# Sums of squares by patch: three rows side by side, turned into columns by DMAs, in place of nine one-column products

## The chip, the cores and the metric

The kernel runs on one core of one Trainium2 chip. The metric is the device time of one execution in microseconds (us); lower is better. All numbers are float32, and each matrix product in float32 is two instructions on TensorE. Engines are called as the profile calls them: PE (TensorE; PEld its weight loads), DVE (VectorE), ACT (ScalarE), POOL (GpSimd), SP (SyncE).

## The reference, cut to what matters

64 images go through a tokenizer and two transformer layers of width C = 256 with 17 tokens per image. The change is in the tokenizer, in its local attention: an image is cut into 144 patches, each embedded by a convolution into 256 channels; nine patches (3 x 3) make a window, and in each window one query (from the mean of the nine) attends to the nine patches. Keys and values come from a layer norm over the 256 channels of each patch:

```python
red = grid.mean(axis=(3, 5))                 # mean of the nine patches
q  = _ln(red, la_ln_q_g, la_ln_q_b) @ la_wq
kv = _ln(win, la_ln_kv_g, la_ln_kv_b) @ la_wkv
# _ln: var = mean(xc * xc); xc * rsqrt(var + 1e-05)
attn = softmax(q * scale @ k);  agg = attn @ v
local_out = red + agg @ la_proj_w + la_proj_b
```

The layer norm of a patch needs the sum of its squared channels. Then follow a class token's global attention, a gated attention, a multi-query attention with a mixture of experts, a retention layer and a ternary MLP, none of which the change touches.

## The kernel before

The work of the tokenizer is done in eight passes (`ITERS`; "window i" below), each with 1152 patches: 128 windows (one per partition) times `NJ` = 9 patches. Channels lie on the partitions, in two halves. Every engine has its own program, and they meet in semaphores; the order of each program is written out by hand.

Window i on PE is `conv(i)`, then `window_kv(i)`. `conv` makes the patch embeddings in six groups of 384 patches (L396, L398), alternating between PSUM banks 0 and 1. ACT's `conv_evac` writes each group twice into SBUF, as `patch_emb` (L946) and squared as `patch_sq` (L947). `window_kv` makes, for each of the nine patches j, keys and values with a column that holds the mean (L414), in banks 2 to 5 by turns; ACT's `kv_evac` empties them (L961) into `kv_raw`, of which there is one, so that it waits for `win_done` of the window before. At the end of `window_kv` comes what is called the statistics here: nine products with a single column (L423) that sum `sq_sum` over the channels, each giving 128 numbers, one per partition, into a column of bank 6 or 7; one such product for the query (L424); and the query itself (L426).

POOL's `window_sums` starts when the last conv group of the window is in SBUF. It adds up the nine patches (L1306 to L1309), scales and squares them (L1310 to L1313), and adds the two halves of `patch_sq` into `sq_sum` (L1314); then `sums_ready` lets PE begin the statistics.

DVE's `window_products` waits for the statistics, squares the means, subtracts them from the mean squares (L1382) and signals `var10` (L1383). ACT turns that into the reciprocal deviation (`window_rstd`, L929 and L931), inside `conv_evac` of the next window, behind its first group (its second in the window after the global attention; in window 7 at once). DVE goes on at L1386 with the query, the scores (L1390, L1397), and after ACT's exponential `window_output` (L1415, L1418), whose last operation (L1419) signals `win_done`. Between the parts of windows 5 to 7 DVE works on the gated attention (L1583 and others).

After window 4 and window 7 the outputs are transposed (L436) and projected. Behind windows 4 and 5 lie products into four strips of 32 columns (L478). The input loads and all other DMAs are issued by SP (L293).

Of the kernel before, what the change touches and what calls it, by code (L numbers as in the profile page):

```python
# [7 lines left out]
ALU = mybir.AluOpType  # L8
ACT = mybir.ActivationFunctionType
AX = mybir.AxisListType  # L10

P = 128
# [7 lines left out]
NJ = 9  # L20
ITERS = 8
XC = NJ * P
CONV_N = 384
NCG = XC // CONV_N
# [5 lines left out]
LC = NWH // 2  # L30
QC = C // 4
FIXED = T * 256 + T * T * 4 + NJ * C + 2 * T * 16
LATER = 25250
NEXP = 8
KVN = C + 1
KVS = KVN + 1
# [32 lines left out]
def build(nc, a, out):  # L69

    ctx = ExitStack()
    with ctx:
# [5 lines left out]
        def sem(name):  # L78
            if name not in sems:
                sems[name] = ctx.enter_context(nc.semaphore(name))  # L80
            return sems[name]

        ps = ctx.enter_context(nc.psum_tensor("ps", [P, 8, 512], F32))
# [7 lines left out]
        avg = sb("avg", [P, P])  # L91
        headavg = sb("headavg", [P, P])
        small = sb("small", [P, 512])
# [25 lines left out]
        def take(n):  # L119
            at[0] += n  # L120
            assert at[0] <= ARENA, at[0]
            return arena[:, at[0] - n:at[0]]
# [14 lines left out]
        patch_sq = take(2 * XC).rearrange("p (m n) -> p m n", m=2)  # L137
# [6 lines left out]
        sq_sum = take(XC)  # L144
        red = take(C).rearrange("p (m n) -> p m n", m=2)
        red_sq = take(C).rearrange("p (m n) -> p m n", m=2)
        rsq_sum = take(P)
# [8 lines left out]
        st10 = take(10)  # L156
        mean10 = take(10)
        aggW = take(4 * C).rearrange("p (i c) -> p i c", i=4)
        tree = take(8 * P).rearrange("p (m n) -> p m n", m=2)

        at[0] = FIXED
# [97 lines left out]
        def after(eng, s, value):  # L259

            if value > 0:
                eng.wait_ge(sem(s), value)
# [92 lines left out]
        def _(pe):  # L355
            mm = nc.tensor.matmul
# [28 lines left out]
            def conv(i, beside=None):  # L385


                for g in range(2 * NCG):
# [11 lines left out]
                    if beside and g in beside:  # L400
                        beside[g]()

            def window_kv(i, drained=(), beside=None):

                waits(drained)
                for j in range(NJ):
                    if j % 3 == 0:

                        pe.wait_ge(sem("conv_evac"), 6 * i + 2 * (j // 3) + 2)
                    b = 2 + 2 * (j % 2)  # L410
                    after(pe, "kv_evac", 9 * i + j - 1)
                    for s in range(2):
                        for kk in range(2):
                            last = mm(ps[:, b + s, 0:KVN], patch_emb[:, kk, j * P:(j + 1) * P],  # L414
                                      w_kvc[:, kk, s, 0:KVN], start=(kk == 0), stop=(kk == 1))
                    last.then_inc(sem("kv_ready"), 1)
                    if beside and j in beside:
                        beside[j]()
                pe.wait_ge(sem("sums_ready"), i + 1)
                after(pe, "win_done", i - 1)  # L420
                st = ps[:, 6 + i % 2, :]
                for j in range(NJ):
                    mm(st[:, 300 + j:301 + j], sq_sum[:, j * P:(j + 1) * P], avg[:, 0:1], start=True, stop=True)  # L423
                mm(st[:, 309:310], rsq_sum, avg[:, 0:1], start=True, stop=True)  # L424
                for kk in range(2):
                    last = mm(st[:, 0:KVN], red[:, kk, :], w_lqc[:, kk, 0:KVN], start=(kk == 0), stop=(kk == 1))  # L426
                last.then_inc(sem("stat_ready"), 1)
# [492 lines left out]
        def _(act):  # L920
            A = nc.scalar.activation
# [33 lines left out]
            def kv_evac(i, beside=None):  # L955

                after(act, "win_done", i)
                for j in range(NJ):
                    act.wait_ge(sem("kv_ready"), 9 * i + j + 1)
                    b = 2 + 2 * (j % 2)  # L960
                    A(kv_raw[:, j, :, 0:KVN], ps[:, b:b + 2, 0:KVN], ACT.Copy).then_inc(sem("kv_evac"), 1)  # L961
                    if beside and j in beside:
                        beside[j]()

# [324 lines left out]
        @block.gpsimd  # L1289
        def _(pool):  # L1290
            G = nc.gpsimd
            steps = [0]

            def link(ins):

                steps[0] += 1
                ins.then_inc(sem("pool_step"), 1)
                pool.wait_ge(sem("pool_step"), steps[0])

            def window_sums(i):  # L1300

                s, r = i // 4, i % 4
                pool.wait_ge(sem("conv_evac"), 6 * i + 6)

                after(pool, "stat_ready", i)
                link(G.tensor_tensor(tree, patch_emb[:, :, 0:4 * P], patch_emb[:, :, 4 * P:8 * P], ALU.add))  # L1306
                link(G.tensor_tensor(tree[:, :, 0:2 * P], tree[:, :, 0:2 * P], tree[:, :, 2 * P:4 * P], ALU.add))
                link(G.tensor_tensor(red_sq, tree[:, :, 0:P], tree[:, :, P:2 * P], ALU.add))
                link(G.tensor_tensor(red_sq, red_sq, patch_emb[:, :, 8 * P:9 * P], ALU.add))  # L1309
                link(G.tensor_scalar(red, red_sq, 1.0 / NJ, None, ALU.mult))  # L1310
                G.tensor_copy(yT[:, :, s * NH + r * P:s * NH + (r + 1) * P], red)
                link(G.tensor_tensor(red_sq, red, red, ALU.mult))
                G.tensor_tensor(rsq_sum, red_sq[:, 0, :], red_sq[:, 1, :], ALU.add)  # L1313
                link(G.tensor_tensor(sq_sum, patch_sq[:, 0, :], patch_sq[:, 1, :], ALU.add))  # L1314
                G.memset(small[:, 396:397], 0.0).then_inc(sem("sums_ready"), 1)

            for i in range(ITERS):
                window_sums(i)
# [3 lines left out]
        def _(dve):  # L1322
# [16 lines left out]
            def link(ins):  # L1339
                need(mark(ins))  # L1340
# [33 lines left out]
            def window_products(i):  # L1374
                dve.wait_ge(sem("stat_ready"), i + 1)
                dve.wait_ge(sem("kv_evac"), 9 * i + 9)
                st = ps[:, 6 + i % 2, :]

                V.tensor_copy(mean10[:, 0:NJ], kv_raw[:, :, 0, C])  # L1379
                link(V.tensor_copy(mean10[:, NJ:NJ + 1], st[:, C:C + 1]))  # L1380
                link(V.tensor_tensor(mean10, mean10, mean10, ALU.mult))
                link(V.tensor_tensor(st10, st[:, 300:310], mean10, ALU.subtract))  # L1382
                V.tensor_scalar(st10, st10, 0.0, EPS_LN, ALU.max, ALU.add).then_inc(sem("var10"), 1)  # L1383
                dve.wait_ge(sem("rstd10"), i + 1)

                link(V.scalar_tensor_tensor(out=q_win, in0=st[:, 0:C], scalar=st10[:, NJ:NJ + 1],  # L1386
                                            in1=bias_row[:, 2 * C:3 * C], op0=ALU.mult, op1=ALU.add))
                prod3 = prodW.rearrange("p (j n) -> p j n", j=NJ)
                V.tensor_tensor(qk_tmp, q_win, bias_row[:, 0:C], ALU.mult)
                link(V.tensor_tensor(prod3, kv_raw[:, :, 0, 0:C],  # L1390
                                     q_win.unsqueeze(1).to_broadcast([P, NJ, C]), ALU.mult))
# [705 lines left out]
```

## Time and profile before

| | |
|---|---|
| median of 3 runs | 1004.6 us (1001.89 to 1005.36) |
| the profiled execution | 1004.17 us, its span 1002.4 us |
| PE busy | 882.7 us, 88% of the span |
| DVE, ACT, POOL busy | 509.1, 267.6, 84.8 us |
| PE idle in front of the transposes after window 7 | 24.79 us, waiting for DVE |
| mean granted clock of PE | 0.937 of full speed |

The profile shows one execution. The span is what the profiler saw of the engines' work; the execution's own time is 1.8 us longer. Busy PE time is modelled for the ends of matmuls, so starts are the better measure of a stretch. A number in brackets at a row's end is the time that the engine sat idle before it, with the engine, tile and line that ended the wait.

### The profile page before, as it was taken

How to read it: one execution, taken by the hardware profiler on the slowest of the kernel's cores; microseconds unless marked ns; L12 is line 12 of the kernel's file. 1: busy time of each engine (PE TensorE's matmuls, PEld its weight loads, DVE VectorE, ACT ScalarE, POOL GpSimd, SP SyncE). 2: the span in 40 equal slices, each digit the busy share in tenths (PEclk: the TensorE clock that was granted, in tenths of full speed). 3: DMA queues.
4: the chain of work that ended last, by engine and by line, in shares of the span. 5: the costliest groups of instructions: out<-in, count | busy, mean ns of one | idle time of the engine just before them, and what ended most of it. 6: DMA issues, size and time to landing. Idle time of an engine off the chain costs nothing. (4 is left out here: it accounts for less than half of the span.)

```text
span 1002.4 us, 13533 instructions
## 1 busy us (share of the span) xinstructions
PE 882.7 (88%) x5740; PEld 657.3 (66%) x5740; DVE 509.1 (51%) x851; ACT 267.6 (27%) x575; POOL 84.8 (8%) x84
## 2 busy tenths in 40 slices
PE   6999999999999983558877999998877999999978
PEld 3768768686585763456555777765664777767756
DVE  2151551615578796495575677747153222366130
ACT  1222322243432221133532211132233111124331
POOL 0304304300402240000000000000000000000000
PEclk9999999999999997687977999998878999999999
DMA  9421321301102000521000000000000002000000
GB/s 313 138 73 37 109 68 41 109 1 41 71 1 72 1 1 0 231 110 53 23 2 1 1 0 1 1 1 1 2 2 0 1 1 79 6 1 1 12 12 22
DMA packets 11877, 41.04 MB, mean 41 GB/s; under 512 B 1776, under 2 KB 4828, under 8 KB 11432
## 3 DMA queue, kind: packets, MB, share of 16 engines
q1 hardware_dynamic: 11816, 40.17, 11.4%
q8 instruction: 45, 0.74, 0.3%
q14 instruction: 16, 0.13, 0.0%
HBM read 39.05 MB, written 1.11 MB: 40 GB/s over the span
## 5 line engine op out<-in xcount | busy, mean ns | idle before, releaser
L657 PE MATMUL ps<-yT,arena 128*128 128x272 f32 x576 | 151.4, 408 | 3.0 <-DVE arena L1856 1.5
L396 PE MATMUL ps<-arena 128*128 128x384 f32 x384 | 138.0, 504 | 9.2 <-DMA arena<-x_rest_dram 9.2
L414 PE MATMUL ps<-arena 128*128 128x257 f32 x576 | 130.5, 387 | 7.0 <-ACT arena L961 5.5
L657 PEld LDWEIGHTS ps<-yT,arena 128*128 128x128 f32 x576 | 109.6, 195 | 36.2 <-issue 12.9
L414 PEld LDWEIGHTS ps<-arena 128*128 128x128 f32 x576 | 111.0, 193 | 26.4 <-ACT arena L961 6.3
L396 PEld LDWEIGHTS ps<-arena 128*128 128x128 f32 x384 | 75.1, 196 | 60.6 <-issue 14.8
L1855 DVE TENSOR_TENSOR arena<-arena,ps 128x272 f32<-128x272 f32 x64 | 27.8, 435 | 105.4 <-ACT arena L1147 102.6
L1147 ACT ACTIVATE arena<-ps 128x272 f32<-128x272 f32 x72 | 28.3, 397 | 187.9 <-PE ps L657 187.8
L696 PE MATMUL ps<-arena 128*128 128x272 f32 x288 | 77.0, 394 | 0.0
L961 ACT ACTIVATE arena<-ps 128x514 f32<-128x514 f32 x72 | 42.9, 598 | 87.3 <-PE ps L414 78.0
L696 PEld LDWEIGHTS ps<-arena 128*128 128x128 f32 x288 | 55.4, 192 | 11.7
L946 ACT ACTIVATE arena<-ps 128x384 f32<-128x384 f32 x48 | 23.5, 490 | 142.1 <-PE ps L398 142.1
L1306 POOL TENSOR_TENSOR arena<-arena 128x1024 f32<-128x1024 f32 x8 | 19.8, 2479 | 284.3 <-ACT arena L947 284.3
L1379 DVE COPY arena<-arena 128x9 f32<-128x9 f32 x8 | 1.4, 170 | 83.0 <-PE ps L426 83.0
L398 PE MATMUL ps<-arena 76*128 76x384 f32 x96 | 38.9, 485 | 0.0
L1599 DVE TENSOR_REDUCE arena<-arena 128x64 f32<-128x64 f32 (+16 forms) x34 | 37.9, 1122 | 0.0
L816 PE MATMUL ps<-xT,arena 128*128 128x272 f32 x128 | 32.0, 411 | 3.4 <-DVE xT L1471 3.3
L478 PE MATMUL ps<-wattn,xT 128*32 128x256 f32 x544 | 31.7, 394 | 3.2 <-ACT arena L1007 3.2
L1418 DVE TENSOR_REDUCE arena<-arena 128x256 f32<-128x2304 f32 x8 | 33.3, 4162 | 0.3
L827 PE MATMUL ps<-arena 128*128 128x272 f32 x128 | 30.6, 396 | 1.2 <-ACT arena L1202 1.2
L816 PEld LDWEIGHTS ps<-xT,arena 128*128 128x128 f32 x128 | 25.0, 198 | 9.5 <-DVE xT L1471 3.7
L664 PE MATMUL ps<-cmbT,sel 8*128 8x272 f32 x64 | 23.6, 448 | 7.7 <-DVE arena L1856 4.3
(286 smaller groups left out, 1243.5 us busy)
## 6 DMA issues: line engine op xcount, KB each, us to landing
arena<-x_main_dram SPq DMA_DIRECT2D x24, 768.0 KB
arena<-experts_dram SPq DMA_DIRECT2D x9, 768.0 KB, 11.8
arena<-x_rest_dram SPq DMA_DIRECT2D x24, 114.0 KB
arena<-w_dram SPq DMA_DIRECT2D x2, 1024.0 KB, 6.5
out_dram<-hT SPq DMA_DIRECT2D x4, 272.0 KB, 2.5
wattn<-attn_qkvg_dram SPq DMA_DIRECT2D x1, 1024.0 KB, 10.3
wtok<-l_qkv_dram SPq DMA_DIRECT2D x1, 768.0 KB
arena<-w_conv_dram SPq DMA_DIRECT2D x1, 512.0 KB
```

The costliest lines, as they stand in the source:

```text
L396: mm(ps[:, g % 2, 0:CONV_N], w_conv[:, kk, m * P:(m + 1) * P], x_main[r][:, kk, :], start=(kk == 0), stop=False)
L398: mm(ps[:, g % 2, 0:CONV_N], w_convr[0:K_REST, m * P:(m + 1) * P], x_rest[r][0:K_REST, :], start=False, stop=True).then_inc(sem("conv_read ...
L414: last = mm(ps[:, b + s, 0:KVN], patch_emb[:, kk, j * P:(j + 1) * P], w_kvc[:, kk, s, 0:KVN], start=(kk == 0), stop=(kk == 1))
L478: last = mm(ps[32 * q:32 * q + 32, banks[g % 4], (t % 2) * n:(t % 2 + 1) * n], src[:, k, s * NH + t * HB:s * NH + (t + 1) * HB], w[:, k, q ...
L657: last = mm(ps[:, 2 + 2 * (n % 2) + w, 0:CH], w_exp[:, n // 2, w, k, (n % 2) * P:(n % 2 + 1) * P], yT[:, k, cols(s, c)], start=(k == 0), s ...
L696: last = mm(ps[:, m, 0:CH], w_exp[:, e, 2, k, m * P:(m + 1) * P], eh[d % 3], start=(d == 0), stop=(d == 17))
L816: last = mm(ps[:, banks[f % len(banks)], 0:CH], w_t1[:, k, f * P:(f + 1) * P], xT[:, k, cols(s, c)], start=(k == 0), stop=(k == 1))
L827: last = mm(ps[:, down_bank(s, c, m), 0:CH], w_t2[:, f, m * P:(m + 1) * P], hid[:, c, f, :], start=(f == 0), stop=(f == 7))
L961: A(kv_raw[:, j, :, 0:KVN], ps[:, b:b + 2, 0:KVN], ACT.Copy).then_inc(sem("kv_evac"), 1)
L1147: A(esil[n % 2], ps[:, 2 + 2 * (n % 2), 0:CH], ACT.Silu).then_inc(sem("esil_ready"), 1)
L1418: link(V.tensor_reduce(qk_tmp, prodW.rearrange("p (j n) -> p n j", j=NJ), AX.X, ALU.add))
L1599: lambda t: V.tensor_reduce(o_[:, t, :], prods[t % 2][:, 0:sizes[t] * QC].rearrange("p (k c) -> p c k", c=QC), AX.X, ALU.add), cuts)
```

## The change

`sq_sum` is now the first thing that POOL makes in a window, with a semaphore of its own, `sq_ready`. A new function `squares(i)` on PE, called behind the kv product of j = 3, multiplies it with 32 columns of `avg` as weights, in three products of 384 patches. They go to partitions 0 to 31, 32 to 63 and 64 to 95 of bank 6 or 7; all rows of a strip are alike. ACT copies the 96 rows behind its kv evacuation of j = 4 into `sq_row`, in the order patch within its window last, so that each partition's three numbers lie together. POOL, behind its sums, issues three DMAs, each of which takes one row of 384 numbers and writes three to each of 128 partitions of `sq_sums`. DVE subtracts the query's mean first, waits for the DMAs (`sq_in`), and then subtracts the nine. The nine one-column products are gone; the statistics wait for `sq_evac`, since they use the same bank.

```diff
--- before.py
+++ after.py
@@ -30,7 +30,7 @@
 LC = NWH // 2
 QC = C // 4
 FIXED = T * 256 + T * T * 4 + NJ * C + 2 * T * 16
-LATER = 25250
+LATER = 25400
 NEXP = 8
 KVN = C + 1
 KVS = KVN + 1
@@ -156,6 +156,8 @@
         st10 = take(10)
         mean10 = take(10)
         aggW = take(4 * C).rearrange("p (i c) -> p i c", i=4)
+        sq_row = take(CONV_N)
+        sq_sums = take(NJ)
         tree = take(8 * P).rearrange("p (m n) -> p m n", m=2)
 
         at[0] = FIXED
@@ -400,6 +402,15 @@
                     if beside and g in beside:
                         beside[g]()
 
+            def squares(i):
+
+                pe.wait_ge(sem("sq_ready"), i + 1)
+                after(pe, "win_done", i - 1)
+                for c in range(NCG):
+                    last = mm(ps[32 * c:32 * c + 32, 6 + i % 2, 0:CONV_N], avg[:, 0:32],
+                              sq_sum[:, c * CONV_N:(c + 1) * CONV_N], start=True, stop=True, skip_group_check=True)
+                last.then_inc(sem("sq_rows"), 1)
+
             def window_kv(i, drained=(), beside=None):
 
                 waits(drained)
@@ -414,13 +425,13 @@
                             last = mm(ps[:, b + s, 0:KVN], patch_emb[:, kk, j * P:(j + 1) * P],
                                       w_kvc[:, kk, s, 0:KVN], start=(kk == 0), stop=(kk == 1))
                     last.then_inc(sem("kv_ready"), 1)
+                    if j == 3:
+                        squares(i)
                     if beside and j in beside:
                         beside[j]()
                 pe.wait_ge(sem("sums_ready"), i + 1)
-                after(pe, "win_done", i - 1)
+                pe.wait_ge(sem("sq_evac"), i + 1)
                 st = ps[:, 6 + i % 2, :]
-                for j in range(NJ):
-                    mm(st[:, 300 + j:301 + j], sq_sum[:, j * P:(j + 1) * P], avg[:, 0:1], start=True, stop=True)
                 mm(st[:, 309:310], rsq_sum, avg[:, 0:1], start=True, stop=True)
                 for kk in range(2):
                     last = mm(st[:, 0:KVN], red[:, kk, :], w_lqc[:, kk, 0:KVN], start=(kk == 0), stop=(kk == 1))
@@ -959,6 +970,12 @@
                     act.wait_ge(sem("kv_ready"), 9 * i + j + 1)
                     b = 2 + 2 * (j % 2)
                     A(kv_raw[:, j, :, 0:KVN], ps[:, b:b + 2, 0:KVN], ACT.Copy).then_inc(sem("kv_evac"), 1)
+                    if j == 4:
+                        act.wait_ge(sem("sq_rows"), i + 1)
+                        after(act, "sq_in", 16 * NCG * i)
+                        A(sq_row[0:96, :].rearrange("p (n j) -> p j n", j=3),
+                          ps[0:96, 6 + i % 2, 0:CONV_N].rearrange("p (j n) -> p j n", j=3),
+                          ACT.Copy).then_inc(sem("sq_evac"), 1)
                     if beside and j in beside:
                         beside[j]()
 
@@ -1303,6 +1320,7 @@
                 pool.wait_ge(sem("conv_evac"), 6 * i + 6)
 
                 after(pool, "stat_ready", i)
+                G.tensor_tensor(sq_sum, patch_sq[:, 0, :], patch_sq[:, 1, :], ALU.add).then_inc(sem("sq_ready"), 1)
                 link(G.tensor_tensor(tree, patch_emb[:, :, 0:4 * P], patch_emb[:, :, 4 * P:8 * P], ALU.add))
                 link(G.tensor_tensor(tree[:, :, 0:2 * P], tree[:, :, 0:2 * P], tree[:, :, 2 * P:4 * P], ALU.add))
                 link(G.tensor_tensor(red_sq, tree[:, :, 0:P], tree[:, :, P:2 * P], ALU.add))
@@ -1310,9 +1328,12 @@
                 link(G.tensor_scalar(red, red_sq, 1.0 / NJ, None, ALU.mult))
                 G.tensor_copy(yT[:, :, s * NH + r * P:s * NH + (r + 1) * P], red)
                 link(G.tensor_tensor(red_sq, red, red, ALU.mult))
-                G.tensor_tensor(rsq_sum, red_sq[:, 0, :], red_sq[:, 1, :], ALU.add)
-                link(G.tensor_tensor(sq_sum, patch_sq[:, 0, :], patch_sq[:, 1, :], ALU.add))
-                G.memset(small[:, 396:397], 0.0).then_inc(sem("sums_ready"), 1)
+                G.tensor_tensor(rsq_sum, red_sq[:, 0, :], red_sq[:, 1, :], ALU.add).then_inc(sem("sums_ready"), 1)
+                pool.wait_ge(sem("sq_evac"), i + 1)
+                after(pool, "var10", i)
+                for c in range(NCG):
+                    G.dma_start(sq_sums[:, 3 * c:3 * c + 3], sq_row[32 * c:32 * c + 1, :]
+                                .rearrange("p (n j) -> p n j", j=3)).then_inc(sem("sq_in"), 16)
 
             for i in range(ITERS):
                 window_sums(i)
@@ -1379,7 +1400,9 @@
                 V.tensor_copy(mean10[:, 0:NJ], kv_raw[:, :, 0, C])
                 link(V.tensor_copy(mean10[:, NJ:NJ + 1], st[:, C:C + 1]))
                 link(V.tensor_tensor(mean10, mean10, mean10, ALU.mult))
-                link(V.tensor_tensor(st10, st[:, 300:310], mean10, ALU.subtract))
+                V.tensor_tensor(st10[:, NJ:NJ + 1], st[:, 309:310], mean10[:, NJ:NJ + 1], ALU.subtract)
+                dve.wait_ge(sem("sq_in"), 16 * NCG * (i + 1))
+                link(V.tensor_tensor(st10[:, 0:NJ], sq_sums, mean10[:, 0:NJ], ALU.subtract))
                 V.tensor_scalar(st10, st10, 0.0, EPS_LN, ALU.max, ALU.add).then_inc(sem("var10"), 1)
                 dve.wait_ge(sem("rstd10"), i + 1)
```

## Rows read from the trace of the kernel before

**Rows 1.** The page's first part: busy us (share of the span) and instructions by engine.

```profile
PE 882.7 (88%) x5740; PEld 657.3 (66%) x5740; DVE 509.1 (51%) x851; ACT 267.6 (27%) x575; POOL 84.8 (8%) x84
```

**Rows 2.** Busy time by stretch, core 0: us; PE, PEld, DVE, ACT, POOL; clock, DMA.

```profile
0.00:223.00 223.00, 210.73 (x869) 154.16 (x870) 79.47 (x136) 64.92 (x138) 50.50 (x54) 1.00 0.29 100
```

**Rows 3.** Timeline of window 0, all engines: start us, us, instruction xcount [idle before].

```profile
37.77 15.84 PE L414 MATMUL ps<-arena 128*128 128x257 f32 x72 [0.42 <-issue]
...
37.90 0.33 SPq L293 DMA_DIRECT2D arena<-x_main_dram  x1
...
45.70 2.63 POOL L1314 TENSOR_TENSOR arena<-arena 128x1152 f32<-128x1152 f32 x1
...
48.44 0.60 ACT L961 ACTIVATE arena<-ps 128x514 f32<-128x514 f32 x1 [1.13 <-PE ps L414]
...
53.44 2.06 PE L423 MATMUL ps<-avg,arena 128*128 128x1 f32 x18
...
55.37 0.36 PE L424 MATMUL ps<-avg,arena 128*128 128x1 f32 x2
```

**Rows 4.** Timeline of PE, windows 4 to 7.

```profile
223.83 7.19 PE L478 MATMUL ps<-wtok,xT 128*32 128x128 f32 x256
...
230.96 2.85 PE L396 MATMUL ps<-arena 128*128 128x384 f32 x8
...
258.98 14.88 PE L478 MATMUL ps<-wattn,xT 128*32 128x256 f32 x272
...
297.65 4.43 PE L396 MATMUL ps<-arena 128*128 128x384 f32 x8
...
302.57 2.74 PE L396 MATMUL ps<-arena 128*128 128x384 f32 x8
...
324.54 14.09 PE L414 MATMUL ps<-arena 128*128 128x257 f32 x56 [2.20 <-ACT arena L961]
...
410.32 1.11 PE L436 MATMUL ps<-ident,arena 128*128 128x128 f32 x4 [24.79 <-DVE arena L1419]
```

**Rows 5.** Timeline of DVE, windows 5 to 7.

```profile
304.02 0.48 DVE L1386 SCALAR_TENSOR_TENSOR arena<-ps,arena 128x256 f32<-128x256 f32 x1 [5.25 <-ACT arena L931]
...
322.96 0.89 DVE L1419 TENSOR_TENSOR arena<-arena 128x256 f32<-128x256 f32 x1
...
330.33 3.64 DVE L1583 TENSOR_TENSOR arena<-arena 128x1088 f32<-128x1088 f32 x1
...
341.77 0.17 DVE L1379 COPY arena<-arena 128x9 f32<-128x9 f32 x1 [1.80 <-PE ps L426]
...
386.56 0.48 DVE L1386 SCALAR_TENSOR_TENSOR arena<-ps,arena 128x256 f32<-128x256 f32 x1 [0.52 <-ACT arena L931]
```

**Rows 6.** Timeline of POOL, window 6.

```profile
319.86 2.37 POOL L1306 TENSOR_TENSOR arena<-arena 128x1024 f32<-128x1024 f32 x1 [48.52 <-ACT arena L947]
...
322.31 1.27 POOL L1307 TENSOR_TENSOR arena<-arena 128x512 f32<-128x512 f32 x1
...
330.20 2.62 POOL L1314 TENSOR_TENSOR arena<-arena 128x1152 f32<-128x1152 f32 x1
```

**Rows 7.** Busy time by stretch of 2 us, window 5's statistics and after.

```profile
298.00:300.00 2.00, 2.00 (x4) 1.01 (x3) 0.66 (x5) 0.00 (x0) 0.00 (x0) 0.50 0.00 0
```

**Rows 8.** Timeline of all engines, windows 0 and 1.

```profile
60.73 0.21 ACT L929 ACTIVATE arena<-arena 128x10 f32<-128x10 f32 x1
...
75.92 3.85 PE L414 MATMUL ps<-arena 128*128 128x257 f32 x17
...
76.84 0.42 DVE L1419 TENSOR_TENSOR arena<-arena 128x256 f32<-128x256 f32 x1
...
77.06 2.41 POOL L1306 TENSOR_TENSOR arena<-arena 128x1024 f32<-128x1024 f32 x1 [28.58 <-ACT arena L947]
```

**Rows 9.** DMA issues: out<-in engine op xcount, KB, median us from issue to landing.

```profile
arena<-ffn_r_dram SPq DMA_DIRECT2D x1, 8.0 KB, 3.2
...
wtok<-ga_proj_w_dram SPq DMA_DIRECT2D x1, 256.0 KB, 14.2
```

## The prediction

> **What bounds the kernel now.** I read the page first: TensorE is busy 88% of the span, no other engine near it [rows 1]. An average over stages says little, so the busy time by stretch comes next: up to 223 us, where windows 0 to 4 lie, PE is busy 210.73 of 223, and nearly all its idle time is the first loads [rows 2]. Then the timeline of window 0, all engines [rows 3]. The reader is to see one stage behind the other on PE without a gap: the kv products (L414) from 37.77, the nine one-column products (L423) from 53.44, L424 at 55.37, then L426 and the next conv. The columns are 18 instructions in 55.37 - 53.44 = 1.93 us, 0.107 each for a single column, so it is not the columns that they cost. POOL's sums end at 48.3, five us before PE asks for them, so they are not what PE waits for.
>
> Then PE's own timeline from window 4 on [rows 4], and that of DVE [rows 5] and POOL [rows 6] beside it, since there the bound changes hands. In windows 6 and 7 PE and DVE work in turns: statistics (PE), first conv group (PE), the two small ScalarE instructions, the scores and output of the window (DVE, L1386 at 304.02 to L1419 at 322.96), and only then may ScalarE empty the next window's kv banks, for which PE sits idle 2.20 before 324.54. After window 7 it sits 24.79 before 410.32 for the last L1419. The chain goes through the statistics on PE each time: DVE waits for it at 341.77 (1.80 idle) and ScalarE's L931, behind conv, lets it go on at 304.02 (5.25 idle). So time taken from the statistics counts in all eight windows, whichever engine is the fuller.
>
> **The change, step by step.**
>
> Removed: 18 instructions per window, 1.93 us on PE [rows 3].
>
> Added on PE, behind kv product j = 3: three products of 384 columns with 32 columns of weights, into three column strips. Each is two instructions; conv's instructions of 384 columns run 8 in 2.74, 0.34 each [rows 4]. Do the strips run side by side? L478 is built so, with four strips: 272 instructions of 256 columns in 14.88 us, 0.055 each, where one after the other they would need 0.34 x 256/384 = 0.23. So four at a time. Three strips then last as long as one: 2 x 0.34 = 0.68. Going from full width to strips and back costs something: L478's 256 instructions of 128 columns should take 64 rounds of 0.109 (half of 14.88/68) = 7.0, and conv starts 7.13 after their start; its first eight take 2.85 instead of 2.74 [rows 4]. That is 0.24; I take 0.25. Squares: 0.93. Bounds: 0.68 with free switches; one after the other, 6 x 0.34 + 0.25 = 2.29.
>
> The Trainium skill (TensorEngine Tiling (Array Packing), Performance Considerations, Instruction Overhead) speaks against this change: a matmul has some 60 cycles of overhead, and one column costs what 60 do. At 2.4 GHz that would be an estimated 0.45 us for the 18 removed instructions, and the trade would lose 0.48 per window, 3.8 in all. The trace shows 0.107 each and decides.
>
> Net per window 1.93 - 0.93 = 1.00, in eight windows -8.0.
>
> The clock: in window 5 the first conv stage behind the statistics took 4.43 instead of 2.74 [rows 4], at a granted clock of 0.50, the 1.2 GHz level [rows 7]. What PE did just before were one-column products. The seven other windows had the same stretch and no fall that follows it. The changed kernel has only L424's two instructions of that kind there, so I take the fall to be gone: -1.7. This conv group is on the chain (it holds the 5.25 of DVE). Bounds: 0 and -1.7.
>
> POOL: the same adds in another order, sq_sum (2.63) first instead of last. PE asks for it after four kv products, about 6.9 after their start (4/9 of the 15.6 to L423), in window 1 at 82.8; POOL starts there at 77.06 and has it at 79.8 [rows 8]. No wait. The sums end where they did. But order matters against DVE. L1419 took 0.89 in window 6 where it met POOL's L1307, ending just behind it, and L1583 took 3.64 in the 2.62 of L1314, both ending within 1.2 of it [rows 5, 6]: a DVE two-input operation stands still until POOL's add is through. In window 6 POOL starts at 319.86. With sq_sum first L1306 (2.37) runs from 322.5 to 324.9, L1419 wants to start at 322.96 and ends at about 325.2 instead of 323.85: +1.4, and all of it goes into PE's wait. In window 7 the two meet more briefly: 0.4, an estimate between 0 and 1.4. In windows 1 to 3 L1419 starts at 76.84, 0.22 ahead of POOL at 77.06 [rows 8]; both hang on the same conv, so that stays. What L1583 loses at 330 now falls away, but DVE had 1.80 to spare there: 0.
>
> The wait for win_done moves ahead to j = 3. Product j = 2 already waits for an evacuation that waits for more than that: 0. Behind PE's new wait for sq_ready stand kv products 4 to 8; behind that for sq_evac the statistics, over four kv products later: 0.
>
> ScalarE: one more evacuation, 96x384, like conv's 0.49. It stands behind kv evacuation j = 4, where ScalarE idles 1.13 per step [rows 3]: 0; without that cover 0.5 per window. The read is strided, which no row shows; up to 1.1 it stays hidden.
>
> DVE: one more small operation (0.17 and a handover, 0.2), ahead of var10. With a conv behind it, hidden; in window 7, where ScalarE takes var10 at once and DVE idles only 0.52 [rows 5], +0.2.
>
> The DMAs: three on POOL's queue, after its last add, 128 pieces of 12 bytes each. Nothing in the trace is issued by POOL. In window 0 the sums end at 48.3. ScalarE takes var10 at 60.73 [rows 8], in the new kernel 1.0 earlier, and DVE needs 0.4 from landing to var10: the deadline is 59.3, 11.0 after the sums. Window 6 has two us more, window 7 as much, since PE's start there is late. Bounds: an issue takes 0.33 on SP [rows 3]; the small load of 8 KB lands after 3.2, the slowest after 14.2 [rows 9]. So the last lands between 3 x 0.33 + 3.2 = 4.2 and 15.2. One behind the other, at 3 x 3.5, it is 10.6. A small transfer on quiet queues is nearer to the 3.2 row, whichever engine issues it: hidden, 0. The Trainium skill (DMA: Bandwidth & Descriptors, Anatomy of one DMA — SWDGE) gives a POOL-issued DMA a fixed 2.0 us; three in a row would be an estimated 6, the same verdict. No run here shows it yet.
>
> Sum: -8.0 - 1.7 + 1.4 + 0.4 + 0.2 = -7.7. The profiled execution took 1004.17 (span 1002.4), 0.4 below the median of 1004.6. So 996.5 by the one, 996.9 by the other; I say 997.0.
>
> **The rivals.**
>
> *The strips overlap poorly.* If each strip begins only when the one ahead is in its second instruction, squares take 4 x 0.34 + 0.25 = 1.6, save 0.3 per window, 2.6 in all, and with the locks (+2.0) and no gain of the clock the time is 1004. For it: the source issues each strip's pair together, and only three are there to overlap. Against it: L478's rate. Fully in a row (2.29) it is +0.36 per window: 1009. The Trainium skill (TensorEngine Tiling (Array Packing), Key Properties) says that a change of tiling mode drains the engine; were that dearer than my 0.25, this is where it would show. Chance 0.12, of it 0.03 for fully in a row.
>
> *The columns land late.* This one ends slower. Place: DVE's wait for sq_in. If the last lands more than 11.2 after the sums, L1419 in windows 1 to 4 slips past POOL's start and is held behind sq_sum: it ends near 80.0 instead of 77.3, the bank is emptied at 80.6, and PE, which wants it two kv products after their start at 75.92, at 79.4, stands 1.2. In window 4 the transposes wait for L1419 directly, 2.7. Together 3 x 1.2 + 2.7 = 6.3, and window 7 adds its lateness once: from about 12.5 the change is a loss. At 15.2 it is some 3.6 x 3 + 5 + 4 + 2 = 22, so 1018. For it: nothing shows how POOL issues, and the pieces are tiny. Against it: three times the small landing still fits. Chance 0.10.
>
> *Locks and clock take most of it back.* The locks cost more than 2.0 (L1419 also meets POOL's later adds), the clock falls in other windows, 1.7 each; with two falls, 1002. Against it: PE is fuller than before, not emptier. Chance 0.10.
>
> **How the numbers follow.** Forecast 0.68, with a range of its own of 993 (no locks, free switches) to 1000.5 (no gain of the clock, ScalarE or locks 2 dearer). 0.3% is 3 us, about what a measurement tells from no change. Faster: the forecast and half of the lock and clock rival, 0.73. Same: its other half and the strips that overlap poorly, 0.14. Slower: late columns 0.10 and strips in a row 0.03, 0.13. The range runs from 993 to 1003: it takes in the lock and clock rival and leaves out the slower cases and part of those about 1004, under 0.2.
>
> **What would show it.** Squares: six instructions in 0.7 to 0.9, three starting together; L424 following the kv products directly, the next conv 1.0 earlier relative to the kv start in every window. L1419 in window 6 longer than 2 us beside L1306. No fall of the clock right behind window 5's statistics. DVE's last subtraction waiting for no DMA, and the columns landed within 8 us of POOL's last add. Wrong: a wait of DVE on the DMA, squares of 1.6 or more, or PE idle before kv j = 2 of windows 1 to 3.

## The result, and the profile after

The changed kernel takes 993.33 us (median of 4 runs, 989.86 to 994.60); the kernel before took 1003.35 beside it. The ratio is 0.9893, 95% interval 0.986 to 0.9926. In two later sets of runs it was 0.987 (0.9841 to 0.9899) and 0.9887 (0.9857 to 0.9916). The forecast of 997.0 had the direction and most of the steps; the gain is larger than forecast, 10 to 13 us instead of 7.6. By the ratio the time is 992.6 (0.9893 x 1003.35), just under the range's lower end of 993, and the two later medians, 990.0 and 991.67, lie under it too. What was too small is one term, the clock.

First PE's own timeline, to be held against [rows 3, 4]. L425 is the kv product (L414 before), L410 the squares, L435 and L437 what is left of the statistics, L398 conv (L396), L489 the products into four strips (L478). Start us, us, instruction xcount, and in brackets the idle time before it.

```profile
38.44 7.17 PE L425 MATMUL ps<-arena 128*128 128x257 f32 x32 [0.42 <-issue]
45.55 0.85 PE L410 MATMUL ps<-arena,avg 128*32 128x384 f32 x6
46.32 8.93 PE L425 MATMUL ps<-arena 128*128 128x257 f32 x40
55.09 0.28 PE L435 MATMUL ps<-avg,arena 128*128 128x1 f32 x2
55.23 1.12 PE L437 MATMUL ps<-arena 128*128 128x257 f32 x4
56.19 2.74 PE L398 MATMUL ps<-arena 128*128 128x384 f32 x8
...
92.13 0.28 PE L435 MATMUL ps<-avg,arena 128*128 128x1 f32 x2
...
219.33 7.20 PE L489 MATMUL ps<-wtok,xT 128*32 128x128 f32 x256
...
290.42 2.74 PE L398 MATMUL ps<-arena 128*128 128x384 f32 x8
...
316.84 3.73 PE L425 MATMUL ps<-arena 128*128 128x257 f32 x16 [3.42 <-ACT arena L972]
...
357.93 6.23 PE L425 MATMUL ps<-arena 128*128 128x257 f32 x16 [3.79 <-ACT arena L972]
...
400.19 1.12 PE L447 MATMUL ps<-ident,arena 128*128 128x128 f32 x4 [24.86 <-DVE arena L1442]
```

The squares stand between two kv stretches, 0.77 from start to start. From the first kv product to the query's one column it is 55.09 - 38.44 = 16.65; before, it was 55.37 - 37.77 = 17.60 [rows 3], and L435's two instructions now take 0.14 instead of 0.22. That is 1.03 a window. The period of a window tells the same: 92.13 - 55.09 = 37.04, where before it was 38.07. Up to the strips behind window 4 it adds up to 4.50 (223.83 - 219.33), five times 1.03 less 0.67 by which the first window began later in this execution (38.44 against 37.77); its first loads had come 0.86 later.

Then DVE and POOL in windows 6 and 7, for [rows 5, 6]. L1442 is DVE's last operation of a window (L1419), L1409 the query (L1386), L1400 the first after the statistics (L1379); L1323 is POOL's sq_sum (L1314), L1324 its widest add of the embeddings (L1306), L1335 the DMAs.

```profile
295.10 0.48 DVE L1409 SCALAR_TENSOR_TENSOR arena<-ps,arena 128x256 f32<-128x256 f32 x1 [3.51 <-ACT arena L942]
...
314.04 2.12 DVE L1442 TENSOR_TENSOR arena<-arena 128x256 f32<-128x256 f32 x1
...
331.35 0.17 DVE L1400 COPY arena<-arena 128x9 f32<-128x9 f32 x1 [0.74 <-PE ps L437]
...
356.39 0.86 DVE L1442 TENSOR_TENSOR arena<-arena 128x256 f32<-128x256 f32 x1
```

```profile
49.84 1.81 POOL L1335 DMA_DIRECT2D arena<-arena  x3 [0.79 <-ACT arena L976]
...
284.07 1.67 POOL L1335 DMA_DIRECT2D arena<-arena  x3 [19.24 <-ACT arena L976]
...
310.95 2.63 POOL L1323 TENSOR_TENSOR arena<-arena 128x1152 f32<-128x1152 f32 x1 [25.21 <-ACT arena L958]
313.54 2.33 POOL L1324 TENSOR_TENSOR arena<-arena 128x1024 f32<-128x1024 f32 x1
...
368.37 1.67 POOL L1335 DMA_DIRECT2D arena<-arena  x3 [5.55 <-ACT arena L976]
```

DVE's operation starts 0.50 behind the start of POOL's wide add and ends 0.29 behind its end. And the DMAs' own view says what nothing in the profile before could:

```profile
L1335 POOL DMA_DIRECT2D arena<-arena x24: 537/537/742, 49.8 to 369.5; - x24
...
DMA to landing us min/median/max: 1.9/2.0/2.2
```

An issue takes POOL 0.54 us (0.74 the first time), the columns land 2.0 later, and DVE never waited for them.

The two spans differ by 1002.4 - 992.8 = 9.6. By rows of the two executions: statistics 8 x 1.03 = 8.2 gained; DVE's lock 1.2 and 0.45 lost (PE waits 3.42 and 3.79, it was 2.20 and 3.34); first loads 0.7 lost; 0.1 for DVE's added operation; 0.5 lost after 400 us. That adds up to a gain of 5.3, which leaves 4.3 of the 9.6, and by the rows those are the clock's: in conv of window 5 near 243, in the conv behind window 5's statistics and in the kv products of window 6 it had fallen before and did not now, 1.7 us each, while the fall in window 7's kv products lasts longer and costs 0.8 more (start to start, 2.5 against 1.7).

### The profile page after: what moved, and what is told of

It is laid out like the page before. It is cut to its first block and busy times, and to the rows that moved or that the text cites. A ratio compares the mean times of both kernels' runs of the same rounds, so it can differ in the third digit from the quotient of the medians.

```text
span 992.8 us, 13395 instructions
## 1 busy us (share of the span) xinstructions
PE 869.8 (88%) x5644; PEld 639.5 (64%) x5644; DVE 508.8 (51%) x859; ACT 272.6 (27%) x583; POOL 96.8 (10%) x100
## 3 DMA queue, kind: packets, MB, share of 16 engines
q1 hardware_dynamic: 11816, 40.17, 11.6%
## 5 line engine op out<-in xcount | busy, mean ns | idle before, releaser
L398 PE MATMUL ps<-arena 128*128 128x384 f32 x384 | 134.4, 493 | 10.0 <-DMA arena<-x_rest_dram 10.0
L425 PE MATMUL ps<-arena 128*128 128x257 f32 x576 | 131.7, 387 | 8.7 <-ACT arena L972 7.2
L425 PEld LDWEIGHTS ps<-arena 128*128 128x128 f32 x576 | 109.7, 192 | 32.3 <-ACT arena L972 13.0
L398 PEld LDWEIGHTS ps<-arena 128*128 128x128 f32 x384 | 73.4, 192 | 59.7 <-issue 12.5
L707 PEld LDWEIGHTS ps<-arena 128*128 128x128 f32 x288 | 55.3, 192 | 11.7
L1323 POOL TENSOR_TENSOR arena<-arena 128x1152 f32<-128x1152 f32 x8 | 22.0, 2750 | 227.5 <-ACT arena L958 227.5
L1400 DVE COPY arena<-arena 128x9 f32<-128x9 f32 x8 | 1.4, 171 | 77.8 <-PE ps L437 77.8
L489 PE MATMUL ps<-wattn,xT 128*32 128x256 f32 x544 | 31.7, 394 | 3.2 <-ACT arena L1024 3.2
```

The lines of the kernel that those rows point to most:

```text
L398: mm(ps[:, g % 2, 0:CONV_N], w_conv[:, kk, m * P:(m + 1) * P], x_main[r][:, kk, :], start=(kk == 0), stop=False)
L489: last = mm(ps[32 * q:32 * q + 32, banks[g % 4], (t % 2) * n:(t % 2 + 1) * n], src[:, k, s * NH + t * HB:s * NH + (t + 1) * HB], w[:, k, q ...
L707: last = mm(ps[:, m, 0:CH], w_exp[:, e, 2, k, m * P:(m + 1) * P], eh[d % 3], start=(d == 0), stop=(d == 17))
```

## The experiments

Each was timed beside the kernel before, on one chip for those of one set (e1 to e4, e5 to e8, e9 to e12). "Clock" is the mean granted clock of the timed executions; for the kernel before it is 0.935 in all three sets (61 executions, mean 1002.9 us).

**e1 and e12: the changed kernel again.**

> The changed kernel once more, nothing edited, for another profile and a narrower ratio. The first profile divides the 9.6 us between the spans into 8.3 on TensorE's statistics (1.03 in each of eight windows), 1.7 lost to POOL's locks in windows 6 and 7, 0.7 lost at the start, and 4.3 gained by the clock (three falls gone, one longer). Theory A: the falls are gone because of the change, so other executions show the same: ratio 0.989 to 0.991, and no fall between 235 and 345 us in this profile. Theory B: which falls a single execution meets is chance, and only 6 us belong to the change: ratio 0.992 to 0.995, and falls at other places than in the first profile of this kernel.

> The changed kernel a third time, beside the three above on one chip. If the clock's part of the gain belongs to the change, the ratio to the kernel before is again 0.987 to 0.991, with a mean granted clock of its runs above 0.940 (the kernel before: 0.935), and no fall follows the statistics. If it was chance: 0.992 to 0.995.

Measured: 990.0 (ratio 0.987, interval 0.9841 to 0.9899; clock 0.943) and 991.67 (0.9887, interval 0.9857 to 0.9916; clock 0.942). The profile of e1 has a fall behind PE's wait at 315 and one near 358, that of e12 one at 355; neither has one behind the statistics. The spread of one kernel, 986.9 to 995.3, goes with the clock: the two fastest executions of e12 had 0.946, its slowest 0.938. Both ratios lie below theory B's 0.992 to 0.995; that of e1 is even under theory A's 0.989 to 0.991, which its interval reaches. So theory A is the nearer one, with one of its details fallen: e1 did meet a fall between 235 and 345.

**e2: the kernel before again.**

> The kernel before against itself, nothing edited. Theory A: ratio 1.000 within 0.2%, and the profile shows again a fall of the clock in conv of window 5 (near 243), behind the statistics of window 5 (near 298) and in the kv products of window 6 (near 325). Theory B: ratio 1.000, but at least one of these three falls is missing or elsewhere.

Measured: 1004.0, ratio 1.0016 (0.9996 to 1.0036). The falls are not where they were. Of the three, the one near 243 is gone, and so are those near 298 and 325; in their place the clock fell behind the statistics of window 3 and in the projection after window 4:

```profile
170.82 4.43 PE L396 MATMUL ps<-arena 128*128 128x384 f32 x8
...
194.68 5.38 PE L447 MATMUL ps<-xT,wtok 128*128 128x256 f32 x16 [0.73 <-issue]
...
324.59 12.40 PE L414 MATMUL ps<-arena 128*128 128x257 f32 x56 [2.19 <-ACT arena L961]
```

The last row is the one that took 14.09 in the first profile [rows 4]; it took 12.40 behind the same wait. So theory B is right about one thing: which of the places that can lose the clock loses it differs from one execution to the next. What the places are is another question, and e4 to e8 ask it.

**e4: the nine products put back.**

```diff
                 st = ps[:, 6 + i % 2, :]
+                for j in range(NJ):
+                    mm(st[:, 300 + j:301 + j], sq_sum[:, j * P:(j + 1) * P], avg[:, 0:1], start=True, stop=True)
                 mm(st[:, 309:310], rsq_sum, avg[:, 0:1], start=True, stop=True)
```

> The changed kernel with the nine one-column products put back in front of the statistics; their results are not used. TensorE pays 1.93 us more in each window, 15.4 in all, and nothing else changes. If one-column products bring the clock down, falls appear behind the statistics of some windows again, 1.7 us each: time 993.3 + 15.4 + 1.7 to 5 = 1010 to 1014. If the clock falls by chance or for other reasons: 1007 to 1010, with no more falls behind statistics than elsewhere.

Measured: 1015.84, ratio 1.0145 (1.0118 to 1.0172), clock 0.931. The products are 15.4 us and the difference to the changed kernel's 990.0 of the same set is 26, more than the 17 to 20 that I had expected. The profile shows where most of the rest is:

```profile
53.16 2.06 PE L436 MATMUL ps<-avg,arena 128*128 128x1 f32 x18
55.09 0.36 PE L437 MATMUL ps<-avg,arena 128*128 128x1 f32 x2
55.31 1.11 PE L439 MATMUL ps<-arena 128*128 128x257 f32 x4
56.27 4.44 PE L398 MATMUL ps<-arena 128*128 128x384 f32 x8
...
97.01 4.44 PE L398 MATMUL ps<-arena 128*128 128x384 f32 x8
...
305.63 4.42 PE L398 MATMUL ps<-arena 128*128 128x384 f32 x8
...
352.99 4.44 PE L398 MATMUL ps<-arena 128*128 128x384 f32 x8
```

The clock fell behind the statistics of windows 0, 1, 3, 5 and 6, to a granted clock of 0.50 (1.2 GHz instead of 2.4) each time, and the conv behind took 1.7 more (in window 3 the fall began inside the statistics). That is some 8.5 of the 10.4 left. Nothing but the one-column products had come back. Why there are five such falls here and one in each profile of the kernel before stays open.

**e5: the removal alone.** The kernel before, with

```diff
-                for j in range(NJ):
-                    mm(st[:, 300 + j:301 + j], sq_sum[:, j * P:(j + 1) * P], avg[:, 0:1], start=True, stop=True)
+                mm(st[:, 300:309], sq_sum[:, 0:P], avg[:, 0:NJ], start=True, stop=True)
```

> The kernel before with the nine one-column products replaced by a single one of nine columns over the first 128 patches: it leaves out the sums of squares of patches 1 to 8 of each window (all nine get that of patch 0). This is the removal alone. TensorE saves 1.93 - 0.22 = 1.71 in each window, 13.7 in all; POOL's order is the old one, so no lock. If the falls of the clock behind the statistics come from the one-column products, they are gone too, 1.7 to 3 us more: ratio 0.983 to 0.985. If not, 0.986 to 0.987, and falls behind the statistics in this profile as in those of the kernel before.

Measured: 986.52, ratio 0.9838 (0.9818 to 0.9858), clock 0.938. The period of a window is 36.29 against 38.07, 1.78 less, 14.2 in all; the ratio says 16.2.

```profile
52.74 0.36 PE L423 MATMUL ps<-avg,arena 128*128 128x1 f32 x2
...
89.03 0.36 PE L423 MATMUL ps<-avg,arena 128*128 128x1 f32 x2
```

No fall follows the statistics.

**e6: POOL's order alone.** The kernel before, with `sq_sum` as POOL's first add.

> The kernel before with POOL's adds in the changed kernel's order, sq_sum first, and nothing else. If the order alone makes the lock, DVE's last window operation takes 2.1 us in window 6 and 0.86 in window 7 and TensorE waits 3.4 and 3.8 us there instead of 2.2 and 3.35: +1.2 and +0.4, 1.6 us slower, ratio 1.001 to 1.003. Rival: the waits grew for another reason (ScalarE's added copy, the DMAs): then 2.2 and 3.35 stay.

Measured: ratio 1.0028 (1.001 to 1.0046), clock 0.935. L1419 took 2.10 in window 6 and 0.88 in window 7, and PE waited 3.41 and 3.78:

```profile
322.60 2.10 DVE L1419 TENSOR_TENSOR arena<-arena 128x256 f32<-128x256 f32 x1
...
367.64 0.88 DVE L1419 TENSOR_TENSOR arena<-arena 128x256 f32<-128x256 f32 x1
```

```profile
132.39 4.44 PE L396 MATMUL ps<-arena 128*128 128x384 f32 x8
...
325.38 12.40 PE L414 MATMUL ps<-arena 128*128 128x257 f32 x56 [3.41 <-ACT arena L961]
...
369.20 15.14 PE L414 MATMUL ps<-arena 128*128 128x257 f32 x56 [3.78 <-ACT arena L961]
```

So the order alone makes the lock, 2.10 and 3.41 here as 2.12 and 3.42 in the changed kernel, and ScalarE's copy and the DMAs have no part in it. The Trainium skill (SBUF — State Buffer, Who interferes with whom) has it that a DVE instruction with two SBUF inputs and a GpSimd instruction that reads SBUF exclude each other for the whole instruction; the traces agree, 2.10 against 0.42 when POOL is idle. Here the one-column stretches are kept, and so are the falls: behind the statistics of windows 2, 4 and 6.

**e7: the nine products spread out.** The kernel before with `sq_sum` first and, behind kv products j = 3 to 8,

```diff
+                    for n in {3: (0, 1), 4: (2, 3), 5: (4, 5), 6: (6,), 7: (7,), 8: (8,)}.get(j, ()):
+                        mm(st[:, 300 + n:301 + n], sq_sum[:, n * P:(n + 1) * P], avg[:, 0:1], start=True, stop=True)
```

> The kernel before with sq_sum made first and the nine one-column products no longer in one stretch but one or two behind each kv product from j = 3 on. Same products, so TensorE's bare time is the same (0.107 us per instruction, 1.93 a window), plus the locks of 1.6. If it is a stretch of one-column products that brings the clock down, no fall follows the statistics in this profile, and the time is that of the kernel before less 0 to 2: ratio 0.998 to 1.001. If their number counts and not their place, falls remain there: 1.002 to 1.004. Third possibility: their weight loads hide behind the wide kv products, then up to 1 us a window is saved, ratio 0.99, and most of the change's gain could be had without a DMA.

Measured: ratio 0.9998 (0.9981 to 1.0015), clock 0.938.

```profile
38.46 7.17 PE L415 MATMUL ps<-arena 128*128 128x257 f32 x32 [0.42 <-issue]
45.47 0.50 PE L422 MATMUL ps<-avg,arena 128*128 128x1 f32 x4
45.83 1.98 PE L415 MATMUL ps<-arena 128*128 128x257 f32 x8
...
56.06 0.36 PE L426 MATMUL ps<-avg,arena 128*128 128x1 f32 x2
```

From the first kv product to L426 it is 17.60 again: standing between wide products makes them no cheaper, so the third possibility falls. PE's work is that of the kernel before, the lock's 1.6 is there (L1421 took 2.10 and 0.88), and yet the time is the old one and the clock is higher; no fall follows the statistics. Beside e6, which has the same order on POOL and differs only in where the columns stand, it is 2.9 faster (1003.31 against 1006.25), at a clock of 0.938 over 12 executions against 0.935 over 10. One profile with no such fall would say little, as two profiles with the stretch had only one each; together with these times it says that the stretch counts, and not the number of such products.

**e8: squares over the full width.**

```diff
-                    last = mm(ps[32 * c:32 * c + 32, 6 + i % 2, 0:CONV_N], avg[:, 0:32],
+                    last = mm(ps[:, 6 + i % 2, 0:CONV_N], avg[:, :],
```

> The changed kernel with the three products of squares made with 128 columns of weights over the whole width, one after the other into the same bank, instead of in three strips side by side. It leaves out the first two thirds of the sums of squares (the last product overwrites the other two). If the strips really run side by side, squares go from 0.78 us (kv product to kv product) to 6 x 0.323 = 1.94 a window: +9.3 in all, and as much as the whole gain on TensorE: time 999 to 1001, ratio 0.997 to 0.999. If the strips gained little, the time stays within 3 us of the changed kernel's.

Measured: 1000.84, ratio 0.9979 (0.9959 to 0.9999), clock 0.940. Squares are 1.94 from start to start instead of 0.77:

```profile
43.77 2.10 PE L410 MATMUL ps<-arena,avg 128*128 128x384 f32 x6
45.71 8.83 PE L425 MATMUL ps<-arena 128*128 128x257 f32 x40
```

The period of a window is 38.00 and the whole gain on PE is spent, as expected. By PE's work and the lock this kernel should be 1.1 slower than the one before (-0.6 + 1.6 + 0.1); it is 2.1 faster (by the interval 0.1 to 4.1), and again the clock is higher and no fall follows the statistics.

**e3 and e11: two ways round the lock.** e3 makes `sq_sum` after POOL's four adds of the embeddings, with squares behind j = 5 and ScalarE's copy behind j = 6. e11 leaves the order and cuts the widest add in four:

```diff
-                link(G.tensor_tensor(tree, patch_emb[:, :, 0:4 * P], patch_emb[:, :, 4 * P:8 * P], ALU.add))
+                for n in range(4):
+                    last = G.tensor_tensor(tree[:, :, n * P:(n + 1) * P], patch_emb[:, :, n * P:(n + 1) * P],
+                                           patch_emb[:, :, (4 + n) * P:(5 + n) * P], ALU.add)
+                link(last)
```

> The changed kernel with POOL's sq_sum made after the four adds of the embeddings instead of before them, squares behind kv product j = 5 and ScalarE's copy behind j = 6. If it is the order of POOL's adds that holds DVE's last window operation (2.12 us in window 6, 0.86 in window 7 where 0.43 is its own time), it should take about 0.9 in window 6 and 0.45 in window 7, TensorE should resume 1.2 and 0.4 earlier, and the time fall by 1 to 1.6 us against the changed kernel (ratio to before 0.987 to 0.990), less up to 0.4 if the columns of window 7 now land behind DVE's need. Rival: the 2.12 us have another cause (the evacuations of ScalarE that begin there); then it stays at 2.1 and the time stays that of the changed kernel.

> The changed kernel with POOL's widest add of the embeddings cut into four of 256 columns, about 0.7 us each, so that DVE can get in between. DVE's last window operation takes at most 1.1 in window 6 (2.12 before) and 0.9 in window 7; TensorE waits 2.2 to 2.5 and 3.4 to 3.8 there. 1 to 1.5 us faster than the changed kernel. If instead DVE has to wait until POOL has nothing queued, it stays at 2 us or more and nothing is gained.

e3, DVE, window 6 and 7, and e11, the same:

```profile
312.33 0.88 DVE L1442 TENSOR_TENSOR arena<-arena 128x256 f32<-128x256 f32 x1
...
353.43 0.45 DVE L1442 TENSOR_TENSOR arena<-arena 128x256 f32<-128x256 f32 x1
```

```profile
313.26 0.49 DVE L1445 TENSOR_TENSOR arena<-arena 128x256 f32<-128x256 f32 x1
...
353.95 0.62 DVE L1445 TENSOR_TENSOR arena<-arena 128x256 f32<-128x256 f32 x1
```

Both lift the lock; PE waits 2.20 and 3.36 in e3, 1.80 and 3.52 in e11:

```profile
314.44 3.73 PE L425 MATMUL ps<-arena 128*128 128x257 f32 x16 [1.80 <-ACT arena L972]
...
355.26 4.99 PE L425 MATMUL ps<-arena 128*128 128x257 f32 x14 [3.52 <-ACT arena L972]
```

In time: e3 991.65 (ratio 0.9894, 0.9869 to 0.9919), not below the changed kernel's 990.0 in its set, so the 1 to 1.6 us that I expected do not show; they are under what such runs tell, and its clock was lower (0.940); e11 989.11 (0.9869, 0.9851 to 0.9886), five executions between 988.7 and 990.5, beside 991.67 of the changed kernel. e11 has the lowest median of the kernels here that compute everything. The trace has PE wait 1.9 less in it than in the changed kernel (1.62 and 0.27); that the time is lower too is not shown, as the intervals overlap.

**e9 and e10: columns made late.** Three and five more operations on POOL ahead of the DMAs:

```diff
+                for _ in range(3):
+                    link(G.tensor_tensor(tree, tree, tree, ALU.subtract))
                 pool.wait_ge(sem("sq_evac"), i + 1)
```

> The changed kernel with three more adds on POOL over a scratch tile between its sums and the DMAs, 2.4 us each, 7.3 in all; their result is not used. Theory: the columns have about 8 us to spare in windows 0 to 3 (they land 2.0 us after the last issue at 51.1, and ScalarE takes var10 at 60.5), so the DMAs are hidden with room. Then nothing shows in windows 1 to 5, and window 7 loses 0 to 1: the time is that of the changed kernel plus 0 to 2. Rival: the DMAs already set the time in some window; then each later microsecond costs one there, +7 or more.

> The same with five adds, 12.1 us. The columns now land 4 to 5 us behind ScalarE's need in windows 0 to 3. DVE's last window operation slips past POOL's start and is held behind two of its adds, TensorE stands about 3.6 in front of the third kv product of windows 1 to 3 and 5 in front of the transposes, and windows 6 and 7 lose 4 to 6 each: +25, time 1013 to 1020. If lateness is cushioned somewhere I don't see, less than +12.

With one tile as both inputs such an operation takes 1.95, not 2.4, so the delays are about 6 and 10 us. e9: 990.26, ratio 0.9895 (0.9867 to 0.9923), the changed kernel's time; its DMAs are issued at 54.49 in window 0. DVE does wait for them, 1.3 to 2.6 us in windows 0 to 3, but not PE: DVE is done at 58.10, and ScalarE comes for var10 only at 59.72, behind its own evacuations.

```profile
57.73 0.17 DVE L1407 TENSOR_TENSOR arena<-arena 128x9 f32<-128x9 f32 x1 [1.31 <-DMA arena<-arena]
```

e10: 1004.76, ratio 1.0017 (1.0 to 1.0035), 13 slower than the changed kernel. DVE, POOL and PE of e10:

```profile
60.77 0.17 DVE L1407 TENSOR_TENSOR arena<-arena 128x9 f32<-128x9 f32 x1 [3.31 <-DMA arena<-arena]
```

```profile
57.54 1.80 POOL L1337 DMA_DIRECT2D arena<-arena  x3 [0.30 <-POOL arena L1333]
```

```profile
78.77 3.73 PE L425 MATMUL ps<-arena 128*128 128x257 f32 x16 [1.11 <-ACT arena L972]
...
193.39 1.07 PE L447 MATMUL ps<-ident,arena 128*128 128x128 f32 x4 [3.50 <-DVE arena L1444]
...
375.31 6.64 PE L425 MATMUL ps<-arena 128*128 128x257 f32 x16 [12.90 <-ACT arena L972]
```

PE waits 1.1 in windows 1 to 3, 2.7 more than before in front of the transposes (3.50 against 0.80), and 9.1 more in window 7, where the added operations also lock DVE. This is the rival "the columns land late", brought about on purpose. Its price in the first five windows is what the prediction had for it (1.2 and 2.7); my expectation for e10, +25, had the delay too long. In e10 ScalarE sits idle 2.2 for var10 in window 0. Counted from the first kv product, the DMAs are issued 3.9 earlier in e9 and 9.2 earlier in the changed kernel, so e9 has some 1.7 us to spare there and the changed kernel 7.

## Why the prediction fell short

*The squares.* Forecast 0.93 a window, net -8.0. Measured 16.65 - (17.60 - 1.93) = 0.98, and 0.08 back behind them, net -8.2. The strips run side by side (0.77 against 1.94 in e8); what is left for the switches is 0.30, where L478's rows had said 0.25. The rivals of poor overlap, 0.12, are out, and so is the estimate of 0.45 for the removed products (the Trainium skill, TensorEngine Tiling (Array Packing), Instruction Overhead): taking 16 of the 18 instructions away gave 1.78 a window (e5), and the measurement decides.

*The lock.* Forecast +1.4 in window 6 and +0.4 in window 7; measured 1.2 and 0.45, and shown to be the order's doing (e6, e3, e11).

*The DMAs.* Forecast hidden, landing between 4.2 and 15.2 us after the sums and rather early. They landed about 4 after them (three issues and the last landing take 3.3), and there were 7 us to spare in window 0. ScalarE's strided copy took 0.68 instead of 0.49 and stayed covered. One wait was overlooked: POOL stands for ScalarE's copy before it issues, up to 19 us in window 5, so in the later windows it is the copy and not the sums that sets when they land. It cost nothing: DVE waits for no DMA in any of the eight windows.

*The clock: the step that failed.* The prediction took one fall, that behind window 5's statistics, as gone: -1.7, "bounds 0 and -1.7". That the fall hangs on the one-column stretch was right; the size and its bound were not: by the runs the clock gave about 5 us, of which the stretch accounts for 2 to 3. I had counted the falls of one execution. The profiles since show that each statistics stage with its one-column stretch is a place where the clock may fall, and that executions differ in which places are hit. In four profiled executions with the stretch in one piece (the two of the kernel before, e4, e6) 10 falls follow the statistics of windows 0 to 6; in ten without it (the changed kernel three times, e3, e5, e7 to e11) none does; that is 10 of 28 places against 0 of 70, five of the 10 in e4. In numbers of time, the timed executions of the changed kernel average 991.3 us at a clock of 0.942 (15 executions), those of the kernel before 1002.9 at 0.935 (61). Of the difference of 11.6, PE's work less the lock and DVE's operation is 6.5 (8.2 - 1.6 - 0.1). The rest, 5.1, is the clock's by subtraction. The other kernels without the stretch, each against what its rows add up to, bear it out at a smaller size: e7 1.8 to 2.0 (0.2 faster where rows make it 1.6 to 1.8 slower; 2.9 beside e6), e8 3.2, e5 2.0.

What stays open is how these 5 divide, and with it 2 to 3 us of the gain. Other places lose the clock as well, the waits before the kv products of windows 6 and 7 and the small products near 243, and in e9 and e7 the latter was hit without any statistics stretch. Whether the changed kernel meets fewer of those, and why, was not tried; the difference between 5 and the 2 to 3.2 of e5, e7 and e8 is about as large as the intervals of these runs, which reach 1.7 to 3.3 us to either side.

The clock rival, that falls would take the gain back, had the wrong sign on balance: the changed kernel did meet single falls (in window 6 of e1, longer ones in window 7), but its mean clock rose.

## What to carry to other kernels

A product of one column costs 0.107 us per instruction here, wherever it stands. The trace books 17.3 us of weight loads to the 144 instructions of L423, 0.12 each, so the loads of 128 columns are the likely reason, though no run varied them. Several such sums are cheaper as a few wide products with a few columns of weights, in strips side by side. The turn into columns by three small DMAs took 3.3 us from the first issue to the last landing, and is free where the reader comes later than that. Price the clock by every place that has the pattern, not by the falls that one profile happens to show: take two profiles of the same kernel before counting. And when an operation on POOL is moved, look which two-input operation of DVE starts inside it; here cutting the wide one in pieces was enough.

## What the runs showed of the hardware

- The clock fell to 1.2 GHz (granted 0.50) behind a stretch in which PE was counted busy all the time: 18 one-column instructions, and wide products before and after. It did so in 10 of 28 such places, and in none of the 7 of e7, where the same 18 are spread over the kv products.
- DMAs issued by POOL, 128 pieces of 12 bytes: 0.54 us of POOL's time per issue, and 1.9 to 2.2 us to landing, without a slower case in 24.
- DVE gets in between two queued operations of POOL: in e11 its two-input operation, which came among four adds that took 4.72 together, took 0.49 (0.42 when POOL is idle), and in window 1 of e10 it ended 0.28 behind sq_sum and did not wait for the next add, which had begun at once.
